# Recurrence readout: GpSimd adds halves to quarters in place, VectorE sums two numbers instead of four

**Profiler page.** The page is one execution under the profiler, slowest core; times in us unless marked ns, Lnnn a source line. Parts: engine busy times, 40 slices in busy tenths (PEclk is TensorE's granted clock), DMA queues, the critical chain, the costliest instruction groups (busy, mean ns, idle before and its releaser), DMA issues.

```text
span 1136.9 us, 29388 instructions
## 1 busy us (share of the span) xinstructions
PE 1095.6 (96%) x11069; PEld 530.8 (47%) x11069; DVE 529.4 (47%) x1606; ACT 899.6 (79%) x1399; POOL 131.2 (12%) x215
## 2 busy tenths in 40 slices
PE   9799999978999999999999999999999999999997
PEld 5466666653344444344444343444443443555553
DVE  7999999987131131231221221221321323566663
ACT  4577655656898998998998989989988988667674
POOL 1363566632000000000000000000000000000000
PEclk9899999989999999999999999999999999999999
DMA  4489999970221221221221221321311310313230
GB/s 163 148 275 402 408 404 389 341 283 0 81 93 59 83 88 57 83 88 57 87 85 57 92 80 57 103 69 57 113 58 60 112 59 2 118 66 126 71 124 23
DMA packets 33610, 145.58 MB, mean 128 GB/s; under 512 B 4576, under 2 KB 11788, under 8 KB 32396
## 3 DMA queue, kind: packets, MB, share of 16 engines
q1 hardware_dynamic: 33548, 144.83, 35.7%
HBM read 91.11 MB, written 53.71 MB: 127 GB/s over the span
## 4 chain that ended last, share of the span: by engine, by line
PE 70%; POOL 10%; issue 9%; DVE 6%; ACT 2%; DMA 1%; POOLq 1%; ACTq 0%; SPq 0%; DVEq 0%
PE ps L692 31%; PE ps L706 27%; POOL x_all L1219 4%; POOL arena L1210 3%; POOL x_all L1210 3%; PE ps L835 3%; PE ps L844 3%; PE ps L859 2%; PE ps L688 1%; DMA arena<-cw_d 1%; ACT x_all L1068 1%; PE ps L647 1%; DVE arena L1832 0%; DVE arena L1655 0%; PE ps L734 0%
## 5 line engine op out<-in xcount | busy, mean ns | idle before, releaser
L1111 ACT ACTIVATE arena<-ps 128x400 f32<-128x400 f32 (+4 forms) x864 | 609.9, 762 | 68.6 <-PE ps L692 39.9
L692 PE MATMUL ps<-arena 32*128 32x400 f32 (+1 forms) x3072 | 385.2, 545 | 2.4 <-ACT arena L1111 2.3
L706 PE MATMUL ps<-arena 128*18 128x200 f32 x6144 | 336.4, 336 | 0.0
L706 PEld LDWEIGHTS ps<-arena 128*18 128x18 f32 x6144 | 142.2, 97 | 262.4 <-issue 116.0
L1576 DVE COPY arena<-ps 128x400 f32<-128x400 f32 x32 | 18.4, 574 | 374.6 <-PE ps L706 374.6
L692 PEld LDWEIGHTS ps<-arena 32*128 32x128 f32 (+1 forms) x3072 | 126.9, 177 | 133.5 <-ACT arena L1111 101.6
L603 PE MATMUL ps<-wv_s,arena 128*128 128x128 f32 (+1 forms) x768 | 97.0, 280 | 3.8 <-DMA arena<-ctxT_dram 3.7
L603 PEld LDWEIGHTS ps<-wv_s,arena 128*128 128x128 f32 (+1 forms) x768 | 88.5, 187 | 24.8 <-DMA arena<-ctxT_dram 12.3
L608 PE MATMUL ps<-arena,wk_s 128*128 128x482 f32 (+1 forms) x192 | 85.1, 578 | 0.0
L1151 ACT ACTIVATE arena<-ps,arena 128x400 f32<-128x400 f32 x64 | 37.8, 591 | 47.4 <-PE ps L835 47.3
L1592 DVE TENSOR_TENSOR xo<-ps,x_all 100x128 f32 (+1 forms) x32 | 9.3, 292 | 117.3 <-PE ps L688 117.3
(11 more groups left out here) (177 smaller groups left out, 948.5 us busy)
## 6 DMA issues: line engine op xcount, KB each, us to landing
arena<-v_d SPq DMA_DIRECT2D x30, 864.0 KB, 4.5
arena<-ctxT_dram SPq DMA_DIRECT2D x32, 722.0 KB, 8.7
arena<-k_d SPq DMA_DIRECT2D x30, 722.0 KB, 4.1
v_d<-arena SPq DMA_DIRECT2D x22, 864.0 KB, 10.0
k_d<-arena SPq DMA_DIRECT2D x22, 722.0 KB, 10.9
arena<-cw_d SPq DMA_DIRECT2D x8, 1600.0 KB, 6.3
v_d<-x_all SPq DMA_DIRECT2D x10, 864.0 KB, 10.8
k_d<-x_all SPq DMA_DIRECT2D x10, 722.0 KB, 12.1
```

The source lines that it names most:

```text
L692: return nc.tensor.matmul(ps[0:m, bank, 0:4 * T], kT[u][lo:lo + 32, t * 128:t * 128 + m], qbd[u][lo:lo + 32, :, :], start=True, stop=True)
L706: last = nc.tensor.matmul(ps[32 * j:32 * j + 2 * VW, ACC, un * 200:un * 200 + 200], vst[u][0:m, t, c:c + 2 * VW], pexp[t % 3][0:m, o:o + 200],
L1111: nc.scalar.activation(pexp[t % 3][0:m, 4 * T * lo:4 * T * hi].rearrange("p (a n) -> p a n", a=hi - lo), ps[0:m, bank:bank + hi - lo, 0:4 ...
```

**Timings so far.**

| | us |
|---|---|
| measured, median of 3 (lowest to highest) | 1139.32 (1139.21 to 1140.99) |
| the profiled execution, its own time | 1138.74 |
| its span in the profile | 1136.9 |
| TensorE matmul busy | 1095.6 |
| ScalarE busy | 899.6 |
| VectorE busy | 529.4 |
| GpSimd busy | 131.2 |
| chain that ended last, share on GpSimd, on VectorE, and "issue" | 10%, 6%, 9% |

**Task.**

```python
def step(state, rkv):                       # state: batch, head, 8 x 8
    r_t, k_t, v_t = rkv
    err = jnp.einsum('bhij,bhj->bhi', state, k_t) - v_t
    state = dec * state - et * (err[..., :, None] * k_t[..., None, :])
    n = jnp.maximum(jnp.sqrt(jnp.sum(state * state, axis=(-2, -1), keepdims=True)), 1e-08)
    state = state * jnp.where(n > max_norm, max_norm / n, 1.0)
    wkv = jnp.einsum('bhij,bhj->bhi', state, r_t)
    return (state, wkv)
...
x = _layernorm(x + attn(x));  x = _layernorm(x + xattn(x, ctx_1024));  x = _layernorm(x + ffn(x))
```

**Change tried.** GpSimd, behind the half sums of every even step, adds the two upper of the 4 numbers onto the two lower ones, for both steps of the pair at once and in place. VectorE waits for that and reduces 2 numbers per row, not 4.

```diff
+        quarter_ready = sem("quarter_ready")
...
                     nc.gpsimd.tensor_tensor(half[:, (t - 1) % HALVES, :, :], rp[:, :, 0:D // 2], rp[:, :, D // 2:D],
                                             ALU.add).then_inc(half_ready, 1)
+                    if t % 2 == 0:
+                        pool.wait_ge(half_ready, t)
+                        r = (t - 2) % HALVES
+                        nc.gpsimd.tensor_tensor(half[:, r:r + 2, :, 0:2], half[:, r:r + 2, :, 0:2], half[:, r:r + 2, :, 2:4],
+                                                ALU.add).then_inc(quarter_ready, 1)
...
                 def read_out(t):
 
-                    dve.wait_ge(half_ready, t)
+                    dve.wait_ge(quarter_ready, t // 2)
                     r = (t - 2) % HALVES
-                    V.tensor_reduce(wkv[:, t - 1:t + 1, :], half[:, r:r + 2, :, :], AX.X, ALU.add).then_inc(read_done, 1)
+                    V.tensor_reduce(wkv[:, t - 1:t + 1, :], half[:, r:r + 2, :, 0:2], AX.X, ALU.add).then_inc(read_done, 1)
```

**Outcome.** Change in run time: -0.36%.

| | before | after |
|---|---|---|
| measured in the same comparison, median us | 1139.45 | 1135.50 |
| lowest to highest | 1139.07 to 1140.99 | 1133.82 to 1137.46 |
| the profiled execution, its own time | 1138.74 | 1135.55 |
| its span | 1136.9 | 1133.8 |

The ratio is 0.9964, 95% interval 0.9954 to 0.9973: the changed kernel is 3.9 us faster, where 4.2 us slower was forecast. The profiled execution of the kernel before was quicker than its median, so the two profiles show 3.2 us of it.

A forecast was written before the change was run, and what follows sets the result against it. Taking VectorE to bound the recurrence, it made each pair 0.09 us longer (4.5 us), added 0.4 us at the end, and took plus 4.2 us after rounding: 1143.5 us, range 1138.0 to 1147.5.

The forecast's parts named there:

- VectorE bounds the recurrence: Recurrence: VectorE issues without gaps and nothing behind starts earlier, so a step pair's gain or loss counts about 50 times.
- the shorter reduce saves 0.12 us per pair: VectorE's readout, L1405: reading 128 numbers per partition instead of 256 saves 0.12 us per pair, 6 us in all.
- the new add, by lying over the key multiply, costs VectorE 0.10 to 0.20 us per pair: Key multiply, L1426: GpSimd's new 0.46 us add overlaps and stretches it, costing 0.10 to 0.20 us per pair.
- the odd step's half sum, pushed back, would newly overlap the next key multiply: Odd step's L1219: delayed about 0.25 us, it overlaps the next L1426 by 0.1 to 0.2, costing 0.05 to 0.08 us.
- the last quarter sum costs 0.4 us: End of recurrence: VectorE waits for GpSimd's last new add, 0.54 us more against 0.12 less, so 0.4 us.
- at most 1.6 us could be won: After the recurrence: L1486 waits for L641's matmul, ending at 241.51 behind TensorE's projections, capping the gain at 1.6 us.
- the strongest rival: Recurrence: overlap costs nothing new, VectorE ends 5.5 us sooner, capped at 1137.7 us; faster by over 0.2% got 0.06.

**Why the prediction was wrong.**

The main cause of the 3.9 us: the reduce of half as many numbers makes VectorE's chain of steps shorter, and the add that makes this possible runs on GpSimd at little cost to that chain. The recurrence is taken here from the seventh key multiply to the last error reduce, as nearly all its steps lie there. With the short reduce alone (two of four numbers left out of the sum) it was 6.13 us shorter; with the add alone (VectorE still reducing four numbers) it was 0.42 us longer; with both it was 4.47 us shorter.

In what follows the key multiply is VectorE's product of state and key (L1426 before, L1432 after), the readout its reduce of two steps' numbers (L1405, now L1411), the half sum GpSimd's first add of each step (L1219, now L1220), and the new add is L1225.

- **That VectorE bounds the recurrence and that a pair's gain counts about 50 times: right.** VectorE was busy for 19.9 and 20.0 of 20 us in the windows below, there are 50 readouts, 46 of them between the seventh key multiply and the last error reduce, and the 3.74 us by which VectorE went on earlier were still 3.74 us when it used the output projection's first result (252.80 us, against 256.54).
- **That the shorter reduce saves 0.12 us per pair: right.** Measured 6.13 us over 46 readouts, 0.133 us each.
- **That the new add, by lying over the key multiply, costs VectorE 0.10 to 0.20 us per pair: wrong, and this is the step that failed.** With the add alone the recurrence grew by 0.42 us, 0.01 us per pair. The prediction saw one case, a multiply that took 0.52 us where a running half sum overlapped it by 0.23 us and 0.41 us without, and read it as a price per overlap. What decides is which of the two instructions started first. In the changed kernel a multiply that started 0.03 us ahead of the add took 0.41 us and the add 0.64 instead of 0.46; one that was already held by the half sum took 0.52 us whether the add came 0.31 us later or not at all. The plainest case is a long VectorE multiply with both operands in SBUF, here L1417, in the timeline of the changed kernel:

```profile
139.07 1.88 DVE L1417 TENSOR_TENSOR arena<-arena 128x1664 f32<-128x1664 f32 x1
139.10 2.11 POOL L1225 TENSOR_TENSOR x_all<-x_all 128x128 f32<-128x128 f32 x1
140.86 0.62 DVE L1432 TENSOR_TENSOR arena<-arena 128x256 f32<-128x256 f32 x1
```

  The add started 0.03 us behind it and took 2.11 us, ending 0.26 us behind the multiply, as it also did behind the multiply of 0.41 us. Since the add is issued behind the half sum, it nearly always meets a key multiply that has begun or that the half sum already holds. The exceptions found the add already running and paid: the key multiply right behind L1417, which took 0.62 us, and two behind a transpose, at 72.46 and 98.86 us, with 0.49 us against 0.38 before. Together they cost 0.40 us, nearly the whole 0.42 us of the add alone. The Trainium skill, SBUF — State Buffer, section "Who interferes with whom", has this as a rule: a VectorE instruction with two SBUF inputs contends with a GpSimd instruction that reads SBUF, and issue order decides which one blocks. The trace agrees: the GpSimd add that started second took longer and the multiply did not, with 0.41 us for the multiply and 0.64 for the add, and with 1.88 and 2.11 us.
- **That the odd step's half sum, pushed back, would newly overlap the next key multiply for 0.05 to 0.08 us: right in kind, about half in size.** It overlaps by 0.18 us, and the multiply takes 0.46 us, 0.045 more than the clear 0.41 to 0.42. That happens behind 27 of the 34 readouts between 110 and 240 us. Over the whole stretch the 42 key multiplies right behind a readout cost 15.40 us from start to next start, against 13.94 before: 1.46 us, or 0.03 per pair. It explains why both parts together gave 4.47 us and not 6.13 less 0.42, or 5.71: of the missing 1.24 us this is 1.46, and 0.22 come back in the small instruction L1431 (now L1437), for which no cause was sought. Here GpSimd is first, so VectorE is the one that waits. This overlap needs both parts: with either part alone the half sum overlapped by only 0.03 to 0.05 us and the multiply stayed at 0.41 to 0.42 us. Groups by line and shape, 142 to 236 us of the changed kernel:

```profile
L1432 DVE TENSOR_TENSOR arena<-arena 128x256 f32<-128x256 f32 x54 | 24.8, 460 | 0.0
...
L1225 POOL TENSOR_TENSOR x_all<-x_all 128x128 f32<-128x128 f32 x27 | 14.6, 542 | 2.1
...
L1411 DVE TENSOR_REDUCE arena<-x_all 128x64 f32<-128x128 f32 x27 | 7.4, 275 | 0.0
```

  The multiply's mean is 460 ns, against 440 before in this window; the readout's is 275, against 408.
- **That the last quarter sum costs 0.4 us behind the last step, the shorter reduce taken off: nearly right.** From the last error reduce to VectorE's next work behind the last readout it took 2.55 us before and 3.03 us in the changed kernel with VectorE's wait for TensorE put off, 0.48 us more. With the add alone, where the reduce is not shorter, it was 0.61 us more.
- **That at most 1.6 us could be won, because VectorE then needs a matmul of TensorE that ended at 241.51 us: the floor is there, its place was wrong.** This was the answer to the strongest rival, that the overlap costs nothing new, and it left a gain of more than 0.2% a chance of 0.06; the kernel went the rival's way, with VectorE 3.74 us earlier where the rival said 5.5, and passed the cap. The cap rested on one profile. In the changed kernel that matmul ended at 239.50 us, and over the seven profiles of this kernel and its variants between 238.3 and 241.5. With the short reduce alone VectorE stood still for 2.68 us before it, and the kernel was no faster (1135.36 us) than with the full change (1135.50); with the three instructions that need the matmul moved behind 3.9 us of other work, the same kernel took 1133.30 us. These two medians are 2.1 us apart with intervals that overlap in part; in the profiles the output projection's first result was used 2.26 us earlier. In the changed kernel the wait for TensorE adds 0.14 us. The same move there won nothing measurable (1135.95 us); in its profile the 32 matmuls behind started 0.49 us earlier, but took 6.75 us against 5.94, at a mean granted clock of 0.63 against 0.78 from 248 to 252 us.

Summed up for the changed kernel: per pair the forecast was 0.12 us less and 0.15 to 0.28 us more, and the runs show 0.133 less and 0.036 more (0.009 with the add alone, 0.027 with both). This stretch started 0.12 us later, was 4.47 us shorter, and was followed by 0.61 us more, of which 0.14 is the wait for TensorE, so VectorE went on 3.74 us earlier.

What stays open is why TensorE's projections ended earlier. Windows of the changed kernel (columns: stretch, length, busy us and count of TensorE, its weight loads, VectorE, ScalarE, GpSimd, then granted clock, DMA share, GB/s):

```profile
40.00:60.00 20.00, 19.89 (x82) 11.54 (x81) 19.69 (x43) 10.16 (x19) 7.10 (x11) 0.96 0.53 173
160.00:180.00 20.00, 19.26 (x108) 13.15 (x108) 19.89 (x67) 11.49 (x23) 16.34 (x29) 1.00 1.01 414
180.00:200.00 20.00, 19.50 (x103) 12.62 (x103) 20.00 (x68) 12.70 (x26) 16.52 (x29) 1.00 1.01 406
```

and of the kernel before:

```profile
40.00:60.00 20.00, 20.00 (x79) 12.18 (x78) 19.69 (x43) 10.19 (x18) 5.11 (x9) 0.90 0.48 163
160.00:180.00 20.00, 18.81 (x104) 12.69 (x104) 19.88 (x65) 11.63 (x23) 13.27 (x23) 1.00 1.01 394
180.00:200.00 20.00, 17.85 (x101) 12.11 (x100) 20.00 (x66) 10.90 (x22) 13.35 (x24) 1.00 1.01 393
```

From 40 to 60 us TensorE's mean granted clock was 0.96 against 0.90, and from 160 to 200 us, where the DMA share is 1.01 in both, the queue moved 414 and 406 GB/s against 394 and 393. The clock sets the two profiles of the kernel before (0.90 and 0.91) apart from the five of edited kernels (0.93 to 0.96). A faster VectorE is not the reason: with the add alone, where the recurrence was as long as before, TensorE ended at 239.09 us. The unchanged kernel profiled twice gave 241.51 and 240.34, so part of it changes from one execution to another; but those are also the two latest of the seven ends, and whether the rest is chance was not tried.

**What to carry to other kernels.**

Where GpSimd and VectorE overlap, note which of the two instructions started first before charging either: here work added to GpSimd behind an instruction of VectorE that was already running lengthened the GpSimd instruction, and cost VectorE nearly nothing (0.42 us for 50 adds), as GpSimd had idle time and its result was used later. But it also pushes back what GpSimd does next, and a shorter VectorE instruction brings the following one forward: together they made a new overlap worth 1.46 us. When an engine's gain is limited by another engine's end, take that end from more than one profile, since it can move by more than a gain of this size (1.17 us between two profiles of one kernel here). And a wait that blocks independent work of the same engine (here three small instructions ahead of 3.9 us of statistics) can be moved behind that work; with the short reduce alone this was worth 2.1 us between the medians, and in the full change nothing measurable.

**What the runs showed of the hardware.**

- A running VectorE multiply with both operands in SBUF holds up a GpSimd add that starts just behind it: a 128x128 add took 2.11 us behind a multiply of 1.88 us and 0.64 us behind one of 0.41 us, ending 0.26 us behind the multiply both times, where the undisturbed add at 121.81 us took 0.46 us.
- The other way round VectorE was held for less than the recorded overlap: 0.35 us of overlap with the new add cost the multiply 0.21 us; of overlap with the half sum 0.23 us cost 0.10 us, 0.18 us cost 0.045 us, and 0.04 us nothing. As an estimate from these four, VectorE goes on about 0.13 us before the recorded end of the GpSimd instruction.
- The readout, which reads one SBUF operand, took 0.27 to 0.28 us also where GpSimd's half sum lay over it whole, as at 123.12 us.
- TensorE stood idle from 239.50 to 245.28 us in the changed kernel and had a granted clock of 0.50, its lower level, from 244 to 248 us. The 32 matmuls behind this idle stretch took 5.19 to 6.75 us in the seven profiles, and not longer the longer it had been idle: 5.19 us behind 8.73 us, 6.75 behind 6.49.
